# The experts' W and V products as seven block products of sums, with sums and low parts spread over VectorE, ScalarE and GpSimd

## What was changed

W and V of a quarter (256 hidden units) are each cut into blocks of 2 by 2, as are the tokens (inner halves by token halves). In place of eight block products, seven products of sums of blocks are made, and their results are combined in 7 additions, of which 2 are accumulated in PSUM. GpSimd makes the sums of the weight blocks (`sum_weights`) and, for every expert, the low parts of the sums of the token blocks (`lo_sums`), and takes over the low part of W_out (`lo_out`). VectorE makes the token sums and the additions behind the products (`combine`), the product with the gate (`weigh`) and the other low parts; ScalarE makes all high parts, the copy of the first product and the silu. The hidden activations are stored in fp32 (`h`) and split tile by tile ahead of the third product. W_out's raw buffer goes from 4 to 1, the token tiles' from 4 to 2, the accumulators from 4 to 3, written in place. V and W each have 4 PSUM banks, and the transposes and the third product use V's. A "unit" below is V or W of one quarter.

```diff
--- before.py
+++ after.py
@@ -1132,13 +1132,33 @@
                 turns(eng, turn, quiet_batch, after, free_slots)
 
 
+S1, S2, S3, S4, A11, A12, A22 = range(7)
+B11, B21, B22, T1, T2, T3, T4 = range(7)
+PRODUCTS = (
+    (0, A11, B11, True), (1, S2, T2, True), (2, S1, T1, True), (3, S3, T3, True),
+    (2, S4, B22, False), (0, A12, B21, False), (3, A22, T4, False),
+)
+DONE = {"p1": 1, "p6": 2, "p5": 3, "p7": 4, "p3": 5, "p2": 6, "p4": 7}
+SUMS = {"u2": 1, "u4": 2, "c22": 3, "c12": 4, "c21": 5}
+PARTS = {"c22": 1, "c12": 2, "c11": 3, "c21": 4}
+V_UNIT, W_UNIT = 0, 1
+RAW_OF = (1, 0)
+
+
 def experts(nc, io, x1_dram, tokens_dram, shared):
...
-        silu = [sb(f"silu{i}", [P, HALF]) for i in range(2)]
-        prod = [sb(f"prod{i}", [P, HALF]) for i in range(2)]
-        tok = [sb(f"tok{i}", [P, D]) for i in range(4)]
-        acc = [sb(f"acc{i}", [P, D]) for i in range(4)]
-        new = [sb(f"new{i}", [P, D]) for i in range(2)]
-
-        ps_g = [ps(f"ps_g{i}", [P, HALF]) for i in range(2)]
-        ps_a = [ps(f"ps_a{i}", [P, HALF]) for i in range(2)]
+        raised = [sb(f"raised{i}", [P, HALF]) for i in range(2)]
+        tok = [sb(f"tok{i}", [P, D]) for i in range(2)]
...
+        acc = [sb(f"acc{i}", [P, D]) for i in range(ACCS)]
+
+        banks = [[ps(f"bank{m}{i}", [P, HALF]) for i in range(4)] for m in range(2)]
+        ps_y = banks[V_UNIT][2:4]
+        all_banks = banks[0] + banks[1]
+        part_of_h = {"c11": (0, 0), "c12": (0, 1), "c21": (1, 0), "c22": (1, 1)}
 
         const_loaded = sem("e_const_loaded")
         CONSTS = (1 + EXPERTS) * DMA
...
+                def sum_weights(unit, n_loaded, q, m):
+
+                    raw = wv_raw[q % 2][:, RAW_OF[m]]
+                    a11, a12 = raw[:, 0:QC, 0:P], raw[:, QC:, 0:P]
+                    a21, a22 = raw[:, 0:QC, P:], raw[:, QC:, P:]
+                    eng.wait_ge(wv_loaded[q % 2], 2 * DMA * n_loaded)
+                    wait_count(eng, a_hi_ready, SPLITS * (unit - 1) + 1)
+                    wait_count(eng, a_lo_ready, SPLITS * (unit - 1) + 1)
+                    eng.tensor_tensor(a_sum[:, S1], a21, a22, ALU.add).then_inc(a_summed, 1)
+                    eng.tensor_tensor(a_sum[:, S3], a11, a21, ALU.subtract).then_inc(a_summed, 1)
+                    eng.wait_ge(a_summed, 4 * unit + 1)
+                    eng.tensor_tensor(a_sum[:, S2], a_sum[:, S1], a11, ALU.subtract).then_inc(a_summed, 1)
+                    eng.wait_ge(a_summed, 4 * unit + 3)
+                    eng.tensor_tensor(a_sum[:, S4], a12, a_sum[:, S2], ALU.subtract).then_inc(a_summed, 1)
+
+                def lo_out(e, chunk):
+
+                    eng.wait_ge(o_hi_ready, HC * e + chunk + 1)
+                    eng.tensor_tensor(o_lo[:, chunk, :], o_raw[:], o_hi[:, chunk, :].bitcast(F32),
+                                      ALU.subtract).then_inc(o_lo_ready, 1)
+
+                def lo_sums(e, p):
+
+                    hold(eng, t_sum_hi_ready, PAIRS * e + p + 1, passed)
+                    eng.tensor_tensor(sums_of(t_lo, p), pair_sums(e, p), sums_of(t_hi, p).bitcast(F32), ALU.subtract).then_inc(t_sum_lo_ready, 1)
...
-                def raise_half(out, m, i, half):
-                    cols = slice(half * HALF, (half + 1) * HALF)
-                    for c in range(KC):
-                        mm = product(out, (wv_hi[i][:, m, c, :], wv_lo[i][:, m, c, :]),
-                                     (t_hi[:, c, cols], t_lo[:, c, cols]), c, c == 0, c == KC - 1)
-                    return mm
...
+                def multiply(m, which):
+
+                    bank, a, b, fresh = PRODUCTS[which]
+                    for c in range(QC):
+                        mm = product(banks[m][bank][:], (a_hi[m][:, a, c, :], a_lo[m][:, a, c, :]),
+                                     (t_hi[:, b, c, :], t_lo[:, b, c, :]), fresh and c == 0, c == QC - 1)
+                    mm.then_inc(multiplied, 1)
+
+                def raise_unit(e, q, m):
+
+                    n = QUARTERS * e + q
+                    unit = UNITS * e + 2 * q + m
+                    first = q == 0 and m == V_UNIT
+                    eng.wait_ge(a_hi_ready, SPLITS * (unit + 1))
+                    eng.wait_ge(a_lo_ready, SPLITS * (unit + 1))
+                    if first:
+                        eng.wait_ge(t_hi_ready, 2 * PAIRS * (e + 1))
+                        eng.wait_ge(t_lo_ready, 2 * PAIRS * (e + 1))
+                    if m == V_UNIT:
+                        wait_count(eng, silu_ready, len(PARTS) * (n - 1) + PARTS["c11"])
+                    else:
+                        wait_count(eng, h_ready, len(PARTS) * (n - 1) + PARTS["c11"])
+                    multiply(m, 0)
+                    if first:
+                        eng.wait_ge(t_sum_hi_ready, PAIRS * (e + 1))
+                        eng.wait_ge(t_sum_lo_ready, PAIRS * (e + 1))
+                        wait_count(eng, new_ready, ET * e)
+                    wait_count(eng, combined, len(SUMS) * (unit - 1))
+                    multiply(m, 1)
+                    multiply(m, 2)
+                    multiply(m, 3)
+                    eng.wait_ge(combined, len(SUMS) * unit + SUMS["u4"])
+                    multiply(m, 4)
+                    eng.wait_ge(p1_ready, unit + 1)
+                    multiply(m, 5)
+                    eng.wait_ge(combined, len(SUMS) * unit + SUMS["c22"])
+                    multiply(m, 6)
+
+                for p in range(PAIRS):
+                    turn_pair(0, p)
...
+                def split_sums(unit, m):
+
+                    eng.wait_ge(a_summed, 4 * (unit + 1))
+                    wait_count(eng, multiplied, len(PRODUCTS) * (unit - 1))
+                    eng.activation(a_hi[m][:, S1:S4 + 1].rearrange("p s c h -> p (s c h)"), a_sum[:].rearrange("p s c h -> p (s c h)"),
+                                   ACT.Copy).then_inc(a_hi_ready, 1)
...
+                def copy_p1(unit, m, first=None):
+
+                    eng.wait_ge(multiplied, len(PRODUCTS) * unit + DONE["p1"])
+                    wait_count(eng, combined, len(SUMS) * (unit - 1) + SUMS["u2"])
+                    if first is not None:
+                        eng.wait_ge(t_sum_lo_ready, first)
+                    eng.activation(p1, banks[m][0][:], ACT.Copy).then_inc(p1_ready, 1)
+
+                def gate(e, q, unit, part):
+
+                    own = h_part(q, part)
+                    if part == "c11":
+                        eng.wait_ge(multiplied, len(PRODUCTS) * unit + DONE["p2"])
+                        if q == 0:
+                            wait_count(eng, h_lo_ready, 2 * ET * e)
+                        source = banks[V_UNIT][0][:]
+                    else:
+                        eng.wait_ge(combined, len(SUMS) * unit + SUMS[part])
+                        source = own
+                    eng.activation(own, source, ACT.Silu).then_inc(silu_ready, 1)
+
...
+                    for q in range(QUARTERS):
+                        unit = UNITS * e + 2 * q
+                        split_sums(unit + 1, W_UNIT)
+                        copy_p1(unit, V_UNIT, PAIRS * (e + 1) if q == 0 and later(e) else None)
+                        split_blocks(unit + 1, 2 * e + q // 2 + 1, q, W_UNIT)
+                        split_out(e, QC * q)
+                        for part in ("c22", "c12", "c11", "c21"):
+                            gate(e, q, unit, part)
+                        ends = last and q == QUARTERS - 1
+                        if not ends:
+                            split_sums(unit + 2, V_UNIT)
+                        copy_p1(unit + 1, W_UNIT)
+                        if not ends:
+                            split_blocks(unit + 2, 2 * e + (q + 1) // 2 + 1, (q + 1) % QUARTERS, V_UNIT)
+                        split_out(e, QC * q + 1)
+                    for part in range(2):
+                        split_h(e, 0, part)
+                    for i in range(ET):
+                        if i + 1 < ET:
+                            for part in range(2):
+                                split_h(e, i + 1, part)
...
+                def split_sums(unit, m):
+
+                    eng.wait_ge(a_hi_ready, SPLITS * unit + 1)
+                    eng.tensor_tensor(a_lo[m][:, S1:S4 + 1].rearrange("p s c h -> p (s c h)"), a_sum[:].rearrange("p s c h -> p (s c h)"),
+                                      a_hi[m][:, S1:S4 + 1].bitcast(F32).rearrange("p s c h -> p (s c h)"),
+                                      ALU.subtract).then_inc(a_lo_ready, 1)
...
+                def combine(unit, m, name, out, bank, other, product, needs):
+
+                    eng.wait_ge(multiplied, len(PRODUCTS) * unit + DONE[product])
+                    if needs:
+                        eng.wait_ge(combined, len(SUMS) * unit + SUMS[needs])
+                    eng.tensor_tensor(out, banks[m][bank][:], other, ALU.add).then_inc(combined, 1)
+
+                def weigh(e, q, unit, part):
+
+                    n = QUARTERS * e + q
```

(179 more changed lines are left out.)

322 lines of the change are left out of this document (158 added, 164 removed).

## The computation

```python
def _L0_ffn_ref(x, router_w, router_b, W, V, W_out):
    B, T = (2, 1024)
    D_MODEL, D_HIDDEN = (512, 1024)
    N_EXPERTS, TOP_K = (8, 2)
    N_TOKENS = B * T
    CAPACITY = 2 * N_TOKENS * TOP_K // N_EXPERTS
...
    for e in range(N_EXPERTS):
        tok, slot = jnp.nonzero(top_ids == e, size=CAPACITY, fill_value=(N, 0))
        w = probs_pad[tok, slot][:, None]
        xin = x_pad[tok]
        a = xin @ W[e]
        b = xin @ V[e]
        y = a * (b * jax.nn.sigmoid(b)) @ W_out[e]
        out = out.at[tok].add(y * w)
    return out[:N].reshape(Bq, Tq, D)
x = x + jnp.tanh(g_xattn[0]) * _L0_xattn_ref(_layernorm(x, axis=-1), ctx_2048, mask_BxS2_if0, ...)
x = x + jnp.tanh(g_ffn[0]) * _L0_ffn_ref(_layernorm(x, axis=-1), ...)
```

## Where the time went without the edit

| | before |
|---|---|
| median of 3 runs | 2114.0 us (2113.76 to 2114.81) |
| the profiled execution | 2114.98 us, span 2113.2 us |
| PE busy | 2068.2 us, 98% of the span |
| DVE busy | 1226.7 us, 58% |
| ACT busy | 833.9 us, 39% |
| POOL busy | 646.0 us, 31% |

### Its profile

How to read it: one execution, slowest core, us unless ns; L and a number is a source line. 1 busy time by engine, 2 the same in 40 slices (tenths; PEclk the granted TensorE clock), 3 DMA queues, 4 the chain that set the end, 5 groups by cost and what they waited for, 6 DMA issues and landing times.

```text
span 2113.2 us, 29798 instructions
## 1 busy us (share of the span) xinstructions
PE 2068.2 (98%) x10087; PEld 1711.4 (81%) x10087; DVE 1226.7 (58%) x2685; ACT 833.9 (39%) x1353; POOL 646.0 (31%) x579
## 2 busy tenths in 40 slices
PE   5999999999999999999799999999999999999998
PEld 3888888888888888888688888888888888888887
DVE  7787877788888888887442333423324334243341
ACT  3556665555555555555331321313313223132230
POOL 2145555555555555555101102011030110201202
PEclk8999999999999999999899999999999999999999
DMA  4457544688888888887723224222142221323301
GB/s 146 143 184 248 203 163 128 208 274 270 269 269 270 266 267 268 270 270 236 212 80 100 90 68 140 82 94 94 55 135 98 89 94 57 126 88 97 109 6 60
DMA packets 177197, 334.15 MB, mean 158 GB/s; under 512 B 26480, under 2 KB 61300, under 8 KB 177079
## 3 DMA queue, kind: packets, MB, share of 16 engines
q1 hardware_dynamic: 140428, 231.03, 34.3%
q0 software_dynamic: 33600, 99.92, 14.3%
q10 hardware_dynamic: 3051, 1.73, 0.3%
HBM read 224.20 MB, written 119.05 MB: 162 GB/s over the span
## 4 chain that ended last, share of the span: by engine, by line
PE 51%; DMA 0%; DVE 0%; ACT 0%; issue 0%; POOL 0%; DVEq 0%; POOLq 0%
PE ps_g L1307 6%; PE ps_y L1307 6%; PE ps_y L1309 6%; PE ps_g L1308 6%; PE ps_g L1309 6%; PE ps_y L1308 5%; PE ps_a L1309 5%; PE ps_a L1308 5%; PE ps_a L1307 5%; PE e_ps_t L1301 1%; DMA tok<-tokens_dram 0%; ACT t_hi L1377 0%; DVE t_lo L1420 0%; POOL out_x L1266 0%; DVE new L1469 0%
## 5 line engine op out<-in xcount | busy, mean ns | idle before, releaser
L593 PE MATMUL ps_o<-w_hi,xt_hi 128*128 128x512 f32 x1024 | 423.9, 414 | 0.0
L595 PE MATMUL ps_o<-w_hi,xt_lo 128*128 128x512 f32 x1024 | 403.9, 394 | 0.0
L594 PE MATMUL ps_o<-w_lo,xt_hi 128*128 128x512 f32 x1024 | 401.4, 392 | 0.0
L1266 POOL DMA_INDIRECT out_x<-new,this_ids x64 | 68.4, 1068 | 873.2 <-DVE new L1469 873.2
L731 ACT ACTIVATE xt_hi<-ps_t 128x512 fp32r<-128x512 f32 x256 | 151.9, 593 | 359.4 <-PE ps_t L567 359.4
L1458 DVE TENSOR_TENSOR prod<-ps_a,silu 128x512 f32<-128x512 f32 x128 | 88.5, 692 | 301.8 <-PE ps_a L1309 279.9
L894 DVE SCALAR_TENSOR_TENSOR x<-ps_o,gate,x_in 128x512 f32<-128x512 f32 x256 | 191.8, 749 | 117.0 <-PE ps_o L595 87.6
L595 PEld LDWEIGHTS ps_o<-w_hi,xt_lo 128*128 128x128 f32 x1024 | 192.8, 188 | 43.4
L1400 ACT ACTIVATE h_hi<-prod 128x512 fp32r<-128x512 f32 x128 | 80.9, 632 | 370.1 <-DVE prod L1458 370.1
L593 PEld LDWEIGHTS ps_o<-w_hi,xt_hi 128*128 128x128 f32 x1024 | 193.6, 189 | 35.3
L526 POOL DMA_INDIRECT rows<-pool_dram,plug_rows x188 | 204.8, 1089 | 56.4 <-issue 51.1
(11 more groups left out here) (137 smaller groups left out, 3663.3 us busy)
## 6 DMA issues: line engine op xcount, KB each, us to landing
x_in<-in_x SPq DMA_DIRECT2D x64, 1024.0 KB
out_x<-x SPq DMA_DIRECT2D x63, 1024.0 KB, 5.2
c_in<-in_ctx SPq DMA_DIRECT2D x64, 308.0 KB
tok<-tokens_dram SPq DMA_DIRECT2D x64, 256.0 KB, 2.8
o_raw<-in_W_out SPq DMA_DIRECT2D x64, 256.0 KB, 4.5
weights<-in_W SPq DMA_DIRECT2D x16, 512.0 KB, 3.7
weights<-in_V SPq DMA_DIRECT2D x16, 512.0 KB, 5.4
wv_raw<-in_W SPq DMA_DIRECT2D x16, 512.0 KB
```

The source lines that it names most:

```text
L593: eng.matmul(ps_o[j][:], xt_hi[j][:, own], w_hi[:, c, :], start=c == 0, stop=False)
L594: eng.matmul(ps_o[j][:], xt_hi[j][:, own], w_lo[:, c, :], start=False, stop=False)
L595: mm = eng.matmul(ps_o[j][:], xt_lo[j][:, own], w_hi[:, c, :], start=False, stop=last and c == KC - 1)
```

## Timing with the edit

Run time went down by 2.3%.

The changed kernel takes 2065.2 us, median of 4 runs (2063.91 to 2067.89), against 2114.06 us (2113.76 to 2114.81): a ratio of 0.977, 95% interval 0.9753 to 0.9787. That is 49 us less, where 384 matmuls at 0.227 us would be 87.

A forecast was written before the change was run, and what follows sets the result against it. TensorE was taken to set the time in the experts stage. The sum was written as 2114 - 87 + 21 + 10 + 10 and stated as 2064 us, range 2036 to 2105.

The forecast's parts named there:

- Removed work: W and V products, experts stage: 42 matmuls in place of 48, 384 fewer at 0.227 us, 87 us less.
- Waits of TensorE in each W unit: Fifth product waits for u4: chain about 6.1 us against TensorE's 5.4, so 0.7 us in 32 W units, 21 us.
- V units without waits: From the end of a W unit the chain is 5.0 us, under TensorE's 5.4, so no wait.
- Slower start: First expert: four token-sum low parts on GpSimd, 3.2 us each, behind the weight sums, delay the start about 10 us.
- 10 us for late semaphores and loads: Allowance of some 10 us more in the kernel's total for late semaphores and loads.
- The way to the other side: VectorE and GpSimd slow each other in SBUF; chain grows 2 us in all 64 units: 2175 us; slower 0.11.

The follow-up runs named there:

- the bare count: Kernel before with 42 matmuls in place of 48 per quarter and matrix, nothing else moved, some terms left out of the result: 2027.5 us, ratio 0.9588.

## Looking back

### Why the prediction was right, and where it was off

The measured outcome, 2114.1 to 2065.2 us and so 49 us less, has one main cause: TensorE set the time and has 384 fewer matmuls. Cutting 6 of 48 in the kernel before and nothing else gave 2027.5 us, 86.2 us less. The difference of 38 us to the changed kernel is the price of what was added. The largest part of it, 17.6 us, are waits of TensorE for VectorE's additions between two products.

From the traces, the span after is 39.6 us above that of the cut kernel (2066.0 and 2026.4):

| where | us | what |
|---|---|---|
| before the first transposes | 2.3 | not of the change: this point lay between 1021.7 and 1026.0 us in the executions seen |
| first transposes to second expert | 15.2 | slower start 12.9, four W units 2.3 |
| six experts at 126.4, not 123.5 | 17.5 | W units 2.3 each, first V unit 0.2, W_out part 0.4 |
| last expert and end | 4.6 | W units 1.5, two V units 2.1, wait at the third product 1.0 |

A unit is the seven products of W or of V for a quarter of the hidden units.

Point by point:

- Removed work, 87 us: right in the count, in the price of one and in that nothing stood close behind TensorE. 86.2 were measured.
- Waits of TensorE in each W unit, 0.7 us in each of 32, 21 us: the right place and the right chain, but the 0.7 was not what its terms give. The fifth product waits for VectorE's second addition, u4, which stands at the end of a chain of seven operations: the V unit's last addition (c21), its silu, the high and low part of the next V unit's weight sums, the addition u2, the low part of the weight blocks, u4. The terms written down (0.25, 0.69, 0.60, 1.05, 1.23 and three times 0.69) add up to 5.9 us and not to 6.1; against 5.4 of TensorE's own work that is 0.45 us, or 14 us in 32 units. In the trace the chain is 5.8 us long, from the unit's first matmul at 1497.49 us to u4's end at 1503.29. Neighbouring operations overlap by about 0.08 us, and against that the low part of the blocks took 0.92 us and not 0.69. The fifth product starts 0.42 us late, and its second matmul another 0.1. So 0.54 to 0.63 us were lost in nearly all of the 31 units, 17.6 us in all. With the sums' high part made early on ScalarE, ahead of c21 and silu, these waits went in experts 2 to 7 and the kernel took 2050.0 us. That shows the order to be their cause.
- V units without waits: nearly so. In experts 2 to 7 only the first of an expert loses 0.16 to 0.21 us. In the last expert two more lose 1.35 and 0.77 us; with GpSimd's weight sums and W_out low parts cut to one column they lose nothing.
- Slower start, 10 us: 12.9 were measured, and the mechanism was half right. I put it down to GpSimd's low parts at 3.2 us each behind the weight sums. They took 2.35 each, and GpSimd was idle between them: ahead of the first product ScalarE and VectorE took turns. Letting ScalarE take the next token pair's blocks before the sums of this pair cut 4.2 us from the way to it. GpSimd's queue came in later, at the weight sums for the second unit; with the token sums' low parts made by VectorE 3.5 us went. The other 5 us were not taken apart. The first product waits for all eight token tiles, where that of the kernel before waits for four, and 17.7 us pass from the first transposes to it in place of 6.1; what this costs by itself no run shows.
- 10 us for late semaphores and loads: this was a lump with no row behind it. 9.1 us are there (2.3 before the stage, 2.6 in the W_out parts of experts 2 to 7, 1.1 in their first V units, 2.1 in the last expert's V units and 1.0 at its third product), but only because such things added up so.
- The way to the other side, VectorE and GpSimd slowing each other by 2 us a unit: the effect is real and the size was wrong. With GpSimd's weight sums and W_out low parts cut to one column the kernel took 2049.9 us, 15 less; in its trace 17.7 us were gone, 2.9 of them before the stage began. In the chain it cost 0.24 us a W unit and not 2. The additions u2 and u4, which read PSUM, took 0.68 us beside a busy GpSimd, and the low part of the sums 1.23 as without it (1.22), since GpSimd stood idle then: its next sums go into the buffer which that low part reads. I had left this cost out of the sum.

The stated total of 2064 us agreed with the measured one to 1 us, and that is luck. The terms written down, 2114 - 87 + 21 + 10 + 10, give 2068 and not 2064; with the 14 us that the chain's own terms give they come to 2061. The start was 3 us too small and the waits 3 us too large, which cancelled. With early sums and GpSimd's sums cut to one column together, an expert takes 123.3 us, as with the bare count. So past the first expert nothing over 1 us is left unexplained; of the first expert's slower start 5 us are.

### What to carry to other kernels

Replacing matmuls by sums pays at the price of a matmul only as long as the chain between two products is shorter than TensorE's own work between them: write down that chain for the place where one product waits for another, hand by hand, before counting the engines' total load. VectorE was 70% busy and still held TensorE up, because ScalarE stood in a queue behind a silu that it could have passed; moving one operation brought 15 us. Work that moves to GpSimd was not free for VectorE where both read SBUF (0.99 us in the mean for an operation of 0.69), and a queue that serves the first turn and the steady state alike should be checked for the first turn by itself.

### What the runs showed of the hardware

VectorE and GpSimd held each other up only in some operations. With two inputs in SBUF, VectorE's product took 987 ns in the mean; with one in PSUM 677. Groups of the changed kernel from 1300 to 1900 us (busy us, mean ns, idle before), then two operations that met, from its timeline:

```profile
L1648 DVE TENSOR_TENSOR h<-raised,h 128x512 f32<-128x512 f32 x60 | 59.2, 987 | 2.1
...
L1648 DVE TENSOR_TENSOR h<-bank,h 128x512 f32<-128x512 f32 x20 | 13.5, 677 | 0.0
```

```profile
1505.51 1.28 POOL L1345 TENSOR_TENSOR o_lo<-o_raw,o_hi 128x512 fp32r<-128x512 f32 x1
1505.76 1.58 DVE L1648 TENSOR_TENSOR h<-raised,h 128x512 f32<-128x512 f32 x1
```

GpSimd began first and ran to 1506.79, as long as elsewhere (1.28 us). VectorE, which takes 692 ns in the mean for this where GpSimd's sums are cut to one column, ended at 1507.34, 0.55 us after GpSimd, so all but 0.14 us of its work came after GpSimd's end. It went the other way round too: in the W unit at 1501.77 us VectorE began the low part of the blocks, and GpSimd's sum from 1502.10 on took 1.18 us where it takes 0.73 undisturbed (at 1950.94 us). The Trainium skill, "SBUF — State Buffer", section "Who interferes with whom", says that the ports which these two engines share are an exclusive lock, that a VectorE instruction with two SBUF inputs contends with a GpSimd instruction that reads SBUF, that one with at most one SBUF input, outside the 2-port modes, does not, and that the order of issue decides who blocks. The traces agree, with the numbers above.

TensorE's clock was at its lower level, 1.2 GHz, after pauses. Having idled 11.85 us ahead of the first product, TensorE started matmuls 0.43 us apart in place of 0.227 until 1047 us, at a granted clock of 0.50, and again so from 1054.5 to 1057.5 us, shortly after a pause of 2.40 us. With the token sums' low parts on VectorE there was neither that pause nor the second slow stretch. In the kernel before the first twelve matmuls ran at 0.50 too. So a slow start costs its wait and then half speed on top.
